# A sixteen-batch tower: the weight fold cut into pieces, and a new order of work for the last two batches

**Profiler page.** The page is one execution under the profiler, slowest core; times in us unless marked ns, Lnnn a source line. Parts: engine busy times, 40 slices in busy tenths (PEclk is TensorE's granted clock), DMA queues, the critical chain, the costliest instruction groups (busy, mean ns, idle before and its releaser), DMA issues.

```text
span 4034.0 us, 54201 instructions
## 1 busy us (share of the span) xinstructions
PE 2931.4 (73%) x16742; PEld 1741.7 (43%) x16742; DVE 2640.0 (65%) x12757; ACT 1364.7 (34%) x3555; POOL 2798.0 (69%) x2916
## 2 busy tenths in 40 slices
PE   5267677777778787787777788777777878784275
PEld 3134344453545444454444445454444535453143
DVE  4667657676867767685867767686776768674032
ACT  2122233343424243333433333342434423242133
POOL 0177677777777777777777777777777777777730
PEclk6558677685968777695867768596876869686575
DMA  3023222232323223232322223232222323232210
GB/s 82 13 59 84 65 74 80 65 91 53 95 60 85 70 70 85 59 89 60 89 65 74 80 64 90 54 94 60 79 74 64 89 53 94 52 85 60 58 53 1
DMA packets 123561, 279.33 MB, mean 69 GB/s; under 512 B 53676, under 2 KB 55724, under 8 KB 122886
## 3 DMA queue, kind: packets, MB, share of 16 engines
q0 software_dynamic: 93184, 191.03, 18.6%
q1 hardware_dynamic: 30086, 84.84, 6.7%
HBM read 274.68 MB, written 0.99 MB: 68 GB/s over the span
## 4 chain that ended last, share of the span: by engine, by line
PE 44%; DVE 38%; ACT 9%; issue 4%; POOL 3%; DMA 1%; SPq 0%; POOLq 0%; DVEq 0%
PE psum L1139 5%; PE psum L1444 4%; POOL rowbuf L1112 3%; DVE lw L591 3%; DVE kvn L597 3%; DVE qT L1179 3%; PE psum L1073 2%; DVE cr L833 2%; DVE lw L785 2%; DVE kT L1179 2%; DVE i L781 2%; PE psum L446 2%; DVE prT L1213 2%; DVE bv L828 2%; PE psum L421 1%
## 5 line engine op out<-in xcount | busy, mean ns | idle before, releaser
L1112 POOL DMA_INDIRECT rowbuf<-table,idxT x2912 | 2797.8, 961 | 1083.2 <-issue 881.7
L1179 DVE SCALAR_TENSOR_TENSOR qT<-psum,actT 128x484 f32<-128x484 f32 x256 | 167.7, 655 | 346.8 <-ACT actT L976 346.5
L1434 PE MATMUL psum<-ranks,half_sb 128*128 128x484 f16 x512 | 202.8, 396 | 261.8 <-DVE kT L1179 127.1
L1444 PE MATMUL psum<-qT,ring 128*128 128x242 f32 x1024 | 282.4, 402 | 0.0
L1139 PE MATMUL psum<-rowbuf,wmain 128*32 128x128 f32 x4608 | 213.4, 344 | 94.7 <-DMA rowbuf<-table,idxT 94.3
L1444 PE MATMUL psum<-kT,ring 128*128 128x242 f32 x1024 | 264.2, 382 | 0.0
L1031 PE MATMUL psum<-latt,yT 64*121 64x512 f32 x512 | 219.2, 880 | 45.9 <-DVE lw L591 45.9
L1434 PEld LDWEIGHTS psum<-ranks,half_sb 128*128 128x128 f16 x512 | 50.5, 99 | 447.2 <-DVE qT L1179 254.5
L976 ACT ACTIVATE sm<-psum 128x484 f32<-128x484 f32 x256 | 147.8, 577 | 251.1 <-PE psum L1430 251.1
L1444 PEld LDWEIGHTS psum<-qT,ring 128*128 128x128 f32 x1024 | 221.4, 216 | 20.0 <-issue 1.9
L1429 PE MATMUL psum<-score_hi,half_sb 128*128 128x484 f16 x512 | 202.8, 396 | 31.1 <-ACT actT L976 28.9
(11 more groups left out here) (365 smaller groups left out, 6395.0 us busy)
## 6 DMA issues: line engine op xcount, KB each, us to landing
ring<-blocks SPq DMA_DIRECT2D x128, 512.0 KB
rowbuf<-table,idxT POOLq DMA_INDIRECT x2912
xwin<-x SPq DMA_DIRECT2D x32, 272.2 KB
xT_sb<-xT SPq DMA_DIRECT2D x32, 62.5 KB
const_sb<-const SPq DMA_DIRECT2D x1, 1227.0 KB
half_sb<-half SPq DMA_DIRECT2D x1, 1182.0 KB, 25.4
rowbuf<-lattice SPq DMA_DIRECT2D x1, 1024.0 KB, 23.1
out<-h SPq DMA_DIRECT2D x16, 60.5 KB
```

What stands on the lines that cost most here:

```text
L1112: pool.indirect_dma_start(rowbuf[:, n % SLOTS, i], None, table, bass.IndirectOffsetOnAxis(ap=idxT[b % 2][:, at:at + 1], axis=0))\
L1179: nc.vector.scalar_tensor_tensor(masked[j % 2], ps[5][:, 0:DENSE * T], 64.0, expd[j % 2], ALU.is_gt, ALU.mult)\
L1434: nc.tensor.matmul(ps[5][:, 0:DENSE * T], half_of("sel", 128 * j), ranks[:], start=True, stop=True)\
L1444: last = nc.tensor.matmul(ps[6][:, h * T:h * T + T], ring[:, load % RING, n % LOAD, h], masked[j % 2][:, h * T:h * T + T], start=j == 0 an ...
```

**Timings so far.**

| | before |
|---|---|
| time, median of 3 runs | 4037.14 us (4036.85 to 4047.91) |
| the profiled execution's own time | 4035.78 us |
| span of the profile | 4034.0 us |
| TensorE (PE) busy | 2931.4 us, 73% |
| VectorE (DVE) busy | 2640.0 us, 65% |
| ScalarE (ACT) busy | 1364.7 us, 34% |
| GpSimd (POOL) busy, nearly all of it issuing row fetches | 2798.0 us, 69% |
| GpSimd between two fetch issues, waiting for nothing shown | 881.7 us |

**Reference program.**

```python
def _L0_ffn_ref(x, gate_w, lattice_weights, out_w, out_b, ln_g, ln_b):
    ...
    xW = jnp.einsum('bsd,bskde->bske', x, lattice_weights[indices])
    lattice_out = jnp.einsum('bske,bsk->bse', xW, scores)
    proj = jnp.einsum('bsd,ed->bse', lattice_out, out_w) + out_b   # folded into the weights by the kernel
    ...
def _L2_ffn_ref(x, Wq_pk, pk_keys, Wq, keys_table, values_table, Wo):
    ...                                    # 8 heads, 16 rows of 4096 picked for each token and head
    k = jnp.einsum('bnhk,bnhkd->bnhd', kv_scores, keys_table[ind])
    v = jnp.einsum('bnhk,bnhkd->bnhd', kv_scores, values_table[ind])
    ...                                    # causal attention of 242 tokens for each head
    return out.reshape(b, n, HEADS * DIM) @ Wo

h = h + _L0_attn_ref(_layernorm(h), ...)
h = h + _L0_ffn_ref(_layernorm(h), ...)
...
h = h + _L2_ffn_ref(_layernorm(h), ...)
h = h + _L3_attn_ref(_layernorm(h), ...)
h = h + _L3_ffn_ref(_layernorm(h), ...)
```

**Modification.** The fold runs in pieces of 2, 4 and 2 chunks, each in two memory banks: before the scores of the first attention, after its output, and after the gate of the first experts. In turn 16 the four held sums come first, then the back of batch 13, then heads and dense steps with one sum of batch 15 behind each pair; the other nine go to turn 17, six between the slots of the back of batch 14, three behind the first pair of batch 15. In every turn the head pairs go in the order 3, 0, 1, 2, and the wait for all sums of their batch stands before the second of them; pair 3 is the two dense heads.

```diff
+PAIRS = (3, 0, 1, 2)
...
-        end = [(k - 1) * STEPS + u for u in range(STEPS)] if k == B else []
-        self.work, self.units, self.place = carried + main + end, 0, 0
+        end = [(B - 1) * STEPS + u for u in range(STEPS)]
+        last = end[:4] if k == B else end[4:] if k == B + 1 else []
+        self.work, self.units, self.place, self.end = carried + main + last, 0, 0, k >= B
...
+    def take(self, n):
+        done, self.units = self.units, min(self.units + n, len(self.work))
+        return self.work[done:self.units]
+
+    def pair(self):
+
+        return (self.rest() if not self.dense else self.take(1)) if self.end else self.due(2)
...
-        def fold_tensor(pe):
-            pe.wait_ge(s_lattice, 16)
-            for c in range(8):
-                if c >= 4:
-                    pe.wait_ge(s_folded, c - 3)
+        def fold_tensor(pe, seen, chunks):
+
+            if 0 in chunks:
+                pe.wait_ge(s_lattice, 16)
+            for c in chunks:
+                if c >= 2:
+                    pe.wait_ge(s_folded, seen(s_folded))
                 for e in range(8):
-                    last = nc.tensor.matmul(ps[(0, 1, 2, 5)[c % 4]][0:64, 64 * e:64 * e + 64],
+                    last = nc.tensor.matmul(ps[5 + c % 2][0:64, 64 * e:64 * e + 64],
...
             if b == 0:
                 setup_scalar(act)
-                fold_scalar(act)
             keep_sums(act, seen, seen.due(3))
             ln_scalar(act, seen, yT, units=1, slot=0)
...
             back_scalar(act, seen, 1)
+            if b == 0:
+                fold_scalar(act, seen, range(0, 2))
             att_scalar(act, seen, False, 3)
+            if b == 0:
+                fold_scalar(act, seen, range(2, 6))
             ln_scalar(act, seen, yT2[:], units=1, parts=2 * C)
+            if b == 0:
+                fold_scalar(act, seen, range(6, 8))
             act.wait_ge(s_l0_shift, seen(s_l0_shift))
...
             pe.wait_ge(s_att_qk, seen(s_att_qk))
+            if b == 0:
+                fold_tensor(pe, seen, range(0, 2))
             att_tensor(pe, seen, qT[:, 0], yT, lambda j: y[:, j], False, (2, None))
+            if b == 0:
+                fold_tensor(pe, seen, range(2, 6))
...
             back_tensor(pe, seen, 4)
+            if b == 0:
+                fold_tensor(pe, seen, range(6, 8))
...
             if seen.heads:
-                pe.wait_ge(s_kept, (b + 1) * STEPS)
                 pe.wait_ge(s_d_kept, b + 1)
...
-            for p in range(H2 // 2):
+            for n, p in enumerate(PAIRS):
                 if seen.heads:
+                    if n == 1:
+                        pe.wait_ge(s_kept, (b + 1) * STEPS)
...
-                sum_rows(pe, seen, seen.due(2))
+                sum_rows(pe, seen, seen.pair())
...
                         placed_tensor(pe, seen)
+                        if k == B:
+                            sum_rows(pe, seen, seen.take(HELD))
                         for slot in range(SLOT_COUNT):
                             back_tensor(pe, seen, slot)
-                        sum_rows(pe, seen, seen.due(13))
+                            if k == B + 1 and slot % 3 == 2:
+                                sum_rows(pe, seen, seen.take(1))
                     heads_tensor(pe, seen, k - 2)
```

More of the change, by code:

```diff
@@ L499, in fold_tensor, with fold_scalar @@
                 last.then_inc(s_fold, 1)
[L500 to L504, removed]
+            if 7 in chunks:
+                pe.wait_ge(s_folded, seen(s_folded, 2))
+        def fold_scalar(act, seen, chunks):
+            for c in chunks:
+                act.wait_ge(s_fold, seen(s_fold))
                 for half in range(2):
                     own = slice(64 * half, 64 * half + 64)
-                    folded = ps[(0, 1, 2, 5)[c % 4]][0:64].rearrange("p (e q m d) -> p m q d e", e=8, q=4, m=2)[:, half]
+                    folded = ps[5 + c % 2][0:64].rearrange("p (e q m d) -> p m q d e", e=8, q=4, m=2)[:, half]
                     dst = latt[own].rearrange("p (q d e) -> p q d e", q=4, d=8)[:, :, :, 8 * c:8 * c + 8]
@@ L1009, in front_tensor @@
                 setup_tensor(pe)
-                fold_tensor(pe)
             sum_rows(pe, seen, seen.due(3))
@@ L1348, in heads_scalar @@
                     for i in range(2):
-                        nc.scalar.activation(vh[:, p % 2, :, C * i:C * i + C],
+                        nc.scalar.activation(vh[:, n % 2, :, C * i:C * i + C],
                                              ps[i][0:P, 0:2 * C].rearrange("p (t c) -> p t c", t=2), ACT.Copy)
                     nc.scalar.activation(qp[:], ps[1][:, T:2 * T], ACT.Copy, scale=C ** -0.5).then_inc(s_m_copied, 1)
-                dense_scalar(act, seen, b, range(8 * p, 8 * p + 3))
+                dense_scalar(act, seen, b, range(8 * n, 8 * n + 3))
                 if seen.heads:
@@ L1356, in heads_scalar @@
                         for t in range(2):
-                            n = P if t == 0 else T
-                            last = nc.scalar.activation(pr[:, i, t * T:t * T + n], ps[2 + i][0:P, t * T:t * T + n], ACT.Exp,
+                            m = P if t == 0 else T
+                            last = nc.scalar.activation(pr[:, i, t * T:t * T + m], ps[2 + i][0:P, t * T:t * T + m], ACT.Exp,
                                                         bias=nmax2[:, i, t:t + 1], accum_out=rsum2[:, i, t:t + 1])
                     last.then_inc(s_m_exp, 1)
-                dense_scalar(act, seen, b, range(8 * p + 3, 8 * p + 4))
+                dense_scalar(act, seen, b, range(8 * n + 3, 8 * n + 4))
                 if seen.heads:
@@ L1368, in heads_scalar @@
                     last.then_inc(s_m_norm, 1)
-                dense_scalar(act, seen, b, range(8 * p + 4, 8 * p + 6))
+                dense_scalar(act, seen, b, range(8 * n + 4, 8 * n + 6))
                 if seen.heads:
@@ L1374, in heads_scalar @@
                     last.then_inc(s_m_pTc, 1)
-                dense_scalar(act, seen, b, range(8 * p + 6, 8 * p + 8))
+                dense_scalar(act, seen, b, range(8 * n + 6, 8 * n + 8))
                 if seen.heads:
@@ L1378, in heads_scalar @@
                     nc.scalar.activation(outT[:, p], ps[2][:, 0:T], ACT.Copy).then_inc(s_m_oTc, 1)
-                keep_sums(act, seen, seen.due(2))
+                keep_sums(act, seen, seen.pair())
             if seen.dense:
@@ L1479, in heads_tensor @@
                                      stop=True).then_inc(s_m_prep, 1)
-                dense_tensor(pe, seen, b + 1, range(8 * p, 8 * p + 2))
+                dense_tensor(pe, seen, b + 1, range(8 * n, 8 * n + 2))
                 if seen.heads:
                     pe.wait_ge(s_m_copied, seen(s_m_copied))
-                    if p:
+                    if n:
                         pe.wait_ge(s_m_oTc, seen(s_m_oTc))
                     for t in range(2):
-                        n = P if t == 0 else T
+                        m = P if t == 0 else T
                         for i, half in enumerate((low, high)):
-                            nc.tensor.matmul(ps[2 + i][0:P, t * T:t * T + n], qp[half, tile(t)], own[half, 2 * p + i, 0:n],
+                            nc.tensor.matmul(ps[2 + i][0:P, t * T:t * T + m], qp[half, tile(t)], own[half, 2 * p + i, 0:m],
                                              start=t == 0, stop=False, skip_group_check=True)
@@ L1494, in heads_tensor @@
                     last.then_inc(s_m_sim, 1)
-                dense_tensor(pe, seen, b + 1, range(8 * p + 2, 8 * p + 6))
+                dense_tensor(pe, seen, b + 1, range(8 * n + 2, 8 * n + 6))
                 if seen.heads:
@@ L1500, in heads_tensor @@
                     last.then_inc(s_m_pT, 1)
-                dense_tensor(pe, seen, b + 1, range(8 * p + 6, 8 * p + 8))
+                dense_tensor(pe, seen, b + 1, range(8 * n + 6, 8 * n + 8))
                 if seen.heads:
                     pe.wait_ge(s_m_pTc, seen(s_m_pTc))
-                    v = vh[:, p % 2]
+                    v = vh[:, n % 2]
                     for i, half in enumerate((low, high)):
@@ L1721, in _ @@
                         ranks_scalar(act, seen)
+                        if k == B:
+                            keep_sums(act, seen, seen.take(HELD))
                         for slot in range(SLOT_COUNT):
                             back_scalar(act, seen, slot)
-                        keep_sums(act, seen, seen.due(13))
+                            if k == B + 1 and slot % 3 == 2:
+                                keep_sums(act, seen, seen.take(1))
                         heads_scalar(act, seen, k - 1)
```

**Predicted.** GpSimd's row fetches were taken to pace the kernel almost to the end, with TensorE work queued behind the last fetch. Savings of 55 + 13 + 6.3 = 74 us, fold 0, gave 3963 us, range 3950 to 3985.

**Effect.** Change in run time: -1.7%.

| | before | after |
|---|---|---|
| time, median of 4 runs beside each other | 4042.52 us | 3971.41 us |
| ratio of after to before, 95% interval | | 0.9828 (0.9805 to 0.9852) |
| the profiled execution's own time | 4035.78 us | 3971.55 us |
| span of the profile | 4034.0 us | 3969.7 us |

The median of before is that of the three runs shown at the start and one more. The ratio is worth some 69 us (60 to 79 us by its interval). The kernel does the same work as before: TensorE is busy 2933.9 us instead of 2931.4, GpSimd 2796.7 instead of 2798.0.

What follows compares the result with a forecast made beforehand.

Steps and rivals of the forecast that it cites:

- 55 us of work off the end: Between TensorE's last sum and batch 15's first head scores: 61 us shrink to an estimated 6, so 55 us go.
- 13 us for the pair that needs no fetched rows: At batch 15's head pairs: pair 3 goes ahead of the last fetched rows, saving 13 us more.
- 6.3 us for the fetch stall: In batch 15's fetches: held sums before batch 13's last layers remove GpSimd's 6.6 us stall; fetches end 6.3 us sooner.
- Nothing for the fold: In the set-up and turn 0: the pieces stand in the same chain, so 0 us, give or take 4 us.
- A second chain with 8 us of slack: Before the last rows land: dense steps, batch 14's last layers and six sums must be through; some 8 us of slack.
- A low clock: In the work moved beside batch 15's fetches: a low granted clock would cost up to 20 us.
- Slower through the pair order in the turns between: In all 14 turns between: the new pair order loses 5.5 us each, giving 4040 us; chance of slower 0.01.

**Why the prediction was right, and where it was off.**

The main cause of the 69 us: the work queued behind the last fetched rows shrank from 150.9 to 82.6 us, because batch 14's remaining heads, batch 15's dense steps and batch 14's last layers now run while batch 15's rows are fetched. With all sums of batch 15 put back into turn 16, seven of them ahead of batch 14's heads, and the rest of the change kept, the stretch was 151.5 us and the kernel as slow as before (4043.45 us in one run), though its fetches took no longer than after the change (230.6 us against 230.2).

- **55 us of work off the end.** The prediction took the 61 us between the last sum and the first scores of batch 15, less 6 that must remain. Measured, 5.7 remain, so 55.3 went. With only batch 14's last layers put behind the sums, which also puts the pair of dense heads there, the end grew by 47.6 us; 13.0 of these are the pair, so the layers are worth some 34.6 and the heads and dense steps, by subtraction, the other 20.7.
- **13 us for the pair that needs no fetched rows** (the two dense heads, now the first pair). With the pairs in their old order the end was 13.0 us longer (95.6 instead of 82.6).
- **6.3 us for the fetch stall.** The forecast was that with batch 14's four held sums first, GpSimd would no longer wait for a free slot. From the first fetch of batch 15 to the last sum it was 235.8 us before and 230.2 after. With the held sums moved back behind batch 13's last layers, the 6.6 us stall returned and the stretch was 236.3 us: 5.6 to 6.1 us, a little under the forecast.
- **Nothing for the fold.** The fold in pieces alone changed the time by a factor of 0.9999 (0.9984 to 1.0014); a difference of a few microseconds would not show there. From ScalarE's last copy of the set-up to VectorE's first use of a product with the folded weights it is 35.4 us with the whole fold (31.05 to 66.46) and 36.8 in pieces (31.15 to 67.93), so the pieces cost 1.4 us in turn 0: the two table loads that now stand behind the fold's copies, 1.28 us each, more than use up what overlaps.
- **A second chain with 8 us of slack.** The work moved ahead had to be through when the last rows landed, and the forecast saw 8 us to spare. TensorE waited 12.7 us for rows behind batch 14's last layers, and another 4.6 and 4.4 us behind the pair of dense heads: 9 us of slack for that pair, more for the layers. A low clock was feared there. The moved heads and dense steps ran at a granted clock of 1.00, which is 2.4 GHz; batch 14's last layers ran at 0.52, near the lower level of 1.2 GHz, and cost nothing by it, since these waits stood behind them. They ran at 0.52 before as well (3908 to 3940 us), so the gain is one of order and not of a faster clock in the layers.
- **Slower through the pair order in the turns between**, the strongest way to the other side (5.5 us in each of 14 turns, 77 us): it did not happen. Three traces with the old order had the first fetch of batch 15 between 3647.26 and 3666.55 us, five with the new one between 3650.95 and 3663.03. A loss of half a microsecond a turn is not ruled out by this.

From the first fetch of batch 15 to the end, before took 386.7 us and after 312.8: 74 us less, and 74 was the forecast sum. The predicted time of 3963 us was 8 us low for another reason: its base. It took 74 us off 4037.14 us, the median of three runs; off the median of four, 4042.52, the same 74 us give 3968.5, 3 us from the measured 3971.41. The two traces differ by only 64 us, because batch 15's fetches began at 3647.26 us in the one before and at 3656.91 in the one after. That mark lies ahead of all work that was moved, apart from the fold, which cost 1.4 us, and the pair order, which showed no cost. It also moves in the same code: four kernels that differ only behind that mark had it at 3650.95, 3656.91, 3659.55 and 3663.03 us. On one chip, 17 runs of the kernel before took 4029.11 to 4055.46 us, so the base of the sum was uncertain by more than any of its small terms. What moves the mark was not isolated.

**What to carry to other kernels.**

Where one slow producer is all that is left at the end, list what stands behind its last item in each engine's order, and price each entry by its full length on the chain of waits: here the entries moved ahead took 55.3 and 13.0 us off the end, within a microsecond of their length on that chain. Busy time would have misled: batch 14's last layers were worth some 34.6 us, though before the change TensorE was busy only 15.87 of 32 us in them (3908 to 3940 us). Cutting a piece of work and placing it "in waits" brought nothing here, because the pieces still stood in the same chain and two of them put a function-table load on it; in all they cost 1.4 us. Measure the run-to-run spread of the kernel before first, and read terms smaller than that from marks within one trace rather than from times.

**What the runs showed of the hardware.**

The stretches at the end repeat far better than the whole: 82.6, 82.6 and 82.5 us from the last sum to the end in three kernels that share that code, and 235.8 us twice for the fetches with the stall, while the first fetch of batch 15 lay anywhere from 3647 to 3667 us. Part of that spread is there by turn 1. Two kernels with the same code up to there, the one after the change and the one with all sums of batch 15 put back into turn 16, had their longest wait for new indices, the one for batch 1, of 10.9 and 17.6 us (GpSimd's waits, after first):

```profile
POOL rowbuf L1135 <- DVE idxT L746: 25.9, 10, 10.9
```

```profile
POOL rowbuf L1135 <- DVE idxT L746: 33.9, 9, 17.6
```

A table load took 1.28 us in every place, and where nothing else was waited for the next function started right behind it: in the kernel after, the copies before it end at 55.52 us, the load starts at 55.54, and the square root follows at 56.84. The Trainium skill, in "ScalarE: Activation LUTs", section "What ACT_TABLE_LOAD costs", gives about 1283 ns for the load, which the trace bears out, and adds about 1380 ns of drain, of which the trace shows nothing here.
